# Forming the high part of the row tents on the vector engine: two stacked deformable convolutions on one core

## The chip, the cores and the metric

One NeuronCore of a Trainium2 chip runs the whole program. The metric is device time in microseconds (us). Its engines are called PE (matrix multiply), ACT (ScalarE), DVE (VectorE), POOL (GpSimd) and SP (the queue that issues most DMAs here). Each runs its own instruction stream in order; they wait for each other through semaphores.

## The reference, cut to what matters

```python
def deform(x, w_off, b_off, w, b, masked):
    off = conv3x3(x, w_off) + b_off              # 18 offsets per pixel, and 9 mask values in the second layer
    py, px = base_y + tap_y + off_y, base_x + tap_x + off_x
    val = bilinear(x, py, px)                    # four neighbours, zero outside the image, for each of 9 taps
    if masked: val = val * sigmoid(mask)
    return einsum(val, w) + b
x = x + deform(group_norm(x), ...)               # layer 0; x is (4, 64, 24, 24) float32
x = x + relu(norm(deform(group_norm(x), ..., masked=True)) * gamma + beta)   # layer 1
```

A bilinear weight is a product of two tents, max(0, 1 - |distance|), one over rows and one over columns. The kernel computes both tents for every position of a 5 x 25 patch around the pixel, multiplies them, and applies the result to the transposed image by a matmul.

## The kernel before, in words

Two images are handled at once, so there are four **stages** m: layer 0 for images 0-1 and 2-3 (m = 0, 1), then layer 1 (m = 2, 3). Each stage is cut into three **units** j of 8 image rows, 12 units in all, written (m, j). A tile of a unit has 2 x 192 = 384 columns. Each unit has nine **taps**; the tap number n runs from 0 to 107.

*Per tap.* PE spreads column distances into a bank (job "x", line 904), ACT takes the absolute value into `xa` (line 547), POOL clamps it (line 464), PE spreads the row tent into another bank (job "s", line 896, two matmuls with `ytent` as moving operand), and DVE multiplies the two into `s` (line 724). Then PE samples the image ("windows", line 934), ACT copies the values out (lines 558 to 561), and PE applies the weights ("weighted", line 950).

*Per unit, the row tents.* PE fills a bank with row distances (job "y", line 879). The upper 64 lanes of the 128 repeat the lower 64. ACT writes `ya = |distance|` (`rows`, line 530). DVE writes `yu = min(ya, 1) - 1` (line 700). In layer 1 PE also spreads the mask (line 889) and DVE writes `ym = mask * yu` (line 706). Then the value is split for fp16 matmuls. ACT writes `yh`, an fp16 copy scaled by a 0/1 column `low_y`: zero in lanes 0 to 63, rounded value in lanes 64 to 127 (`y_high`, line 541). DVE writes `ytent = yu - yh` or `ym - yh` in fp16 (`y_low`, line 716): the high part in lanes 0 to 63, the residue in lanes 64 to 127. The tables sum the two on PE.

*The order.* Each engine's stream is one list, made by `program(engine)`. A job has a due number: 18 per unit plus an offset from the tables `UNIT`, `ROW_TENTS`, `LAYER`, `SECOND` and `FIRST`, and the jobs are sorted by it. `ROW_TENTS[0]` is for the first unit of a stage and `ROW_TENTS[1]` for the two others. The row tents are due some 22 to 28 steps ahead of their unit, so they stand between the last taps of the unit before. "split" and "mask split" (lines 505, 522, 670, 677) write the offsets and the mask, quarter by quarter, as high and low fp16 parts. "largest" and "flag" (lines 682 to 690, 869) reduce the largest offset, for a branch that isn't taken with this data.

*The ring.* The banks of x, s, y, mask, norm, xt and flag jobs are four PSUM banks in turn: fill number r waits until fill r - 4 has been taken, by ACT (x, xt, y) or DVE (s, norm, flag, mask). "windows" of a unit also waits until the unit's last s has been taken by DVE (line 925).

Of the kernel before, what the change touches and what calls it, by code (L numbers as in the profile page):

```python
# [7 lines left out]
F32, F16, I32 = mybir.dt.float32, mybir.dt.float16, mybir.dt.int32  # L8
ALU = mybir.AluOpType
ACT = mybir.ActivationFunctionType  # L10
# [6 lines left out]
PAIRS = B // 2  # L17
# [27 lines left out]
YLO = 64  # L45
YROWS = 2 * YLO
# [17 lines left out]
def taps_of(w):  # L64
# [15 lines left out]
}  # L80

ROW_TENTS = [
    {"y": {"PE": -26, "ACT": -27, "DVE": -26}, "mask": {"PE": -25, "DVE": -25}, "y high": {"ACT": -25}, "y low": {"DVE": -23}},
    {"y": {"PE": -28, "ACT": -28, "DVE": -28}, "mask": {"PE": -28, "DVE": -28}, "y high": {"ACT": -25}, "y low": {"DVE": -23}},
]

LAYER = {
# [10 lines left out]
    "flag": {"PE": 1, "DVE": 1},  # L98
}
FIRST = {  # L100
    "largest": {"DVE": -28}, "flag": {"PE": -14, "DVE": -14},
}
FINAL = {
    "final mean": {"DVE": 1, "PE": 1}, "final var": {"DVE": 2, "PE": 2, "POOL": 2},
# [130 lines left out]
def build(nc, x, w_off, w_def, vecs, c_soon, c_late, c_full, c_pos, out):  # L235
    ctx = ExitStack()
    with ctx:
        def sb(name, shape, dt=F32):
            return ctx.enter_context(nc.sbuf_tensor(name, shape, dt))

        def sem(name):
            return ctx.enter_context(nc.semaphore(name))
# [7 lines left out]
        vec = sb("vec", [128, 12])  # L250
# [3 lines left out]
        b_off = [vec[:, l:l + 1] for l in range(LAYERS)]  # L254
        b_def = [vec[:, 2 + l:3 + l] for l in range(LAYERS)]
        gamma, beta = vec[:, 4:5], vec[:, 5:6]
        low_y = vec[0:YROWS, 6:7]
        ident, pair_m, diff_m, block_m = (full[:, 128 * i:128 * (i + 1)] for i in range(4))

        def tables(v):  # L260
# [21 lines left out]
        flag = sb("flag", [1, STAGES], I32)  # L282
# [5 lines left out]
        ya = sb("ya", [YROWS, 2 * UPX])  # L288
        yu = sb("yu", [YROWS, 2 * UPX])
        ym = sb("ym", [YROWS, 2 * UPX])  # L290
        yh = sb("yh", [YROWS, 2 * UPX], F16)
# [6 lines left out]
        y = sb("y", [128, PAIRS, HW])  # L298
# [21 lines left out]
        cleared, warmed, idle_here = sem("cleared"), sem("warmed"), sem("idle_here")  # L320
# [9 lines left out]
        yu_ready, yh_ready, ytent_ready = sem("yu_ready"), sem("yh_ready"), sem("ytent_ready")  # L330
# [14 lines left out]
        def wait_full(eng, name, arg):  # L345

            if (name, arg) in FILL:
                eng.wait_ge(ring_full, FILL[name, arg] + 1)
            else:
                eng.wait_ge(t_full, JOB[name, arg] + 1)  # L350

        def wait_taken(eng, name, arg):

            if name in BY_ACT:
                eng.wait_ge(act_took, ACT_TAKE[name, arg] + 1)
            elif name in BY_DVE:
                eng.wait_ge(dve_took, DVE_TAKE[name, arg] + 1)
            else:
                eng.wait_ge(t_free, JOB[name, arg] + 1)

        def bank(name, arg):

            return ring[:, FILL[name, arg] % RING, :]
# [74 lines left out]
        @block.gpsimd  # L438
        def _(pool):
            nc.gpsimd.memset(idle_x[:, :].bitcast(F32), 0.0).then_inc(idle_here, 1)  # L440
            nc.gpsimd.memset(minus_half[:, :], -0.5).then_inc(cleared, 1)
            for i in range(2):
                nc.gpsimd.memset(pos[i][:, :, :].bitcast(F32), 0.0).then_inc(cleared, 1)
            for i in range(2):
                nc.gpsimd.memset(xpad[i][:, :], 0.0).then_inc(cleared, 1)
            for l in range(LAYERS):
                nc.gpsimd.memset(w_d[l][:, :, :], 0.0).then_inc(cleared, 1)
            for i in range(2):
                nc.gpsimd.memset(msk[i][:, :, :].bitcast(F32), 0.0).then_inc(cleared, 1)
            nc.gpsimd.memset(zeros[:, :], 0.0).then_inc(cleared, 1)  # L450

            def norm(m):
                pool.wait_ge(gvar_ready, m + 1)
                nc.gpsimd.tensor_tensor(rstd[:, m:m + 1], gvar[:, m:m + 1], minus_half[:, :], ALU.pow)\
                    .then_inc(rstd_ready, 1)

            def final_var(p):
                pool.wait_ge(fin_var, p + 1)
                nc.gpsimd.tensor_tensor(fin[:, p, 5:6], fin[:, p, 4:5], minus_half[:, :], ALU.pow).then_inc(fin_rstd, 1)  # L459

            def clamp(n):
                wait_taken(pool, "x", n)
                v = xa[:, n % XA_BUFS, :]
                nc.gpsimd.tensor_scalar(v, v, 1.0, 0.0, ALU.min, ALU.max).then_inc(xu_ready, 1)  # L464

            part = {"x": clamp, "norm": norm, "final var": final_var}
            pool.wait_ge(cleared, 1)
            for name, a in PROGRAM["POOL"]:
                part[name](a)

        @block.scalar
        def _(act):
# [51 lines left out]
            def rows(a):  # L524
                m, j = a
                n = 3 * m + j
                wait_full(act, "y", a)
                if n:
                    act.wait_ge(yu_ready, n)
                nc.scalar.activation(ya[:, :], bank("y", a)[0:YROWS, 0:2 * UPX], ACT.Abs).then_inc(act_took, 1)  # L530

            def y_high(a):
                m, j = a
                n = 3 * m + j
                if n:
                    act.wait_ge(ytent_ready, n)
                if m < PAIRS:
                    act.wait_ge(yu_ready, n + 1)
                else:
                    wait_taken(act, "mask", a)  # L540
                nc.scalar.activation(yh[:, :], (yu if m < PAIRS else ym)[:, :], ACT.Identity, scale=low_y).then_inc(yh_ready, 1)

            def column_distances(n):
                wait_full(act, "x", n)
# [56 lines left out]
            def final_out(p):  # L601
# [2 lines left out]
                    .then_inc(relu_ready, 1)  # L604

            part = {"xt": transposed, "offsets": offsets, "split": split, "sigmoid": sigmoid,
                    "mask split": mask_split, "y": rows, "y high": y_high, "x": column_distances, "values": values,
                    "sums": sums_out, "final out": final_out}
            is_far = {}
            for name, a in PROGRAM["ACT"]:  # L610
# [9 lines left out]
        def _(dve):  # L620
# [81 lines left out]
            def masked(a):  # L702
# [3 lines left out]
                nc.vector.tensor_tensor(ym[:, :], bank("mask", a)[0:YROWS, 0:2 * UPX], yu[:, :], ALU.mult)\  # L706
                    .then_inc(dve_took, 1)

            def y_low(a):
                m, j = a  # L710
                n = 3 * m + j
                dve.wait_ge(yh_ready, n + 1)
                if n >= 2:
                    wait_full(dve, "s", TAPS * (n - 1) - 1)
                d = ytent[n % 2][:, :, :].rearrange("p i c -> p (i c)")
                nc.vector.tensor_tensor(d, (yu if m < PAIRS else ym)[:, :], yh[:, :], ALU.subtract).then_inc(ytent_ready, 1)  # L716
# [85 lines left out]
            def final_out(p):  # L802
# [1 line left out]
                nc.vector.tensor_tensor(res[:, p, :], res[:, p, :], x_mid[:, p, :], ALU.add).then_inc(res_ready, 1)  # L804

            part = {"stats": stats, "aggr": aggr, "norm": norm, "normed": normed, "parts": parts, "split": split,
                    "mask split": mask_split, "largest": largest, "flag": find_far, "y": rows, "mask": masked,
                    "y low": y_low, "s": sampling, "sums": residual, "summed": summed_stats,
                    "final mean": final_mean, "final var": final_var, "final out": final_out}
            is_far = {}  # L810
# [269 lines left out]
```

## Time and profile before

| quantity | value |
|---|---|
| median of 3 runs | 172.09 us (171.88 to 172.75) |
| profiled execution: its own time | 172.25 us |
| profiled execution: span on the core | 170.4 us |
| PE busy | 149.8 us, 88% of the span |
| ACT busy | 106.0 us, 62% |
| DVE busy | 104.5 us, 61% |
| POOL busy | 67.2 us, 39% |
| granted PE clock | 0.989 on average |

The span is the time from the first to the last recorded instruction; the execution's own time is 1.85 us longer. Busy times are sums of instruction durations. Row tents take a small part: 12 each of the instructions of lines 530, 700, 541 and 716, and 6 of line 706.

### The profile page before, as it was taken

What the parts mean: (1) busy time and instruction counts of PE and PEld (TensorE: products, weight loads), DVE (VectorE), ACT (ScalarE), POOL (GpSimd) and SP (SyncE); (2) the same over time, 40 slices, a digit from 0 to 9 for tenths busy, and PEclk for the clock granted to TensorE, in tenths of its full rate; (3) what the DMA queues carried; (4) which work ended last, traced back from release to release, by engine and by line L of the source; (5) the groups of instructions that cost most, each with busy time, mean ns of one, the idle gap of its engine ahead of it and who ended that gap; (6) DMA issues with size and microseconds to landing.
All of it is one profiled execution on the core that took longest, in us unless ns stands there. A gap on an engine that the chain in (4) does not pass through costs nothing.

```text
span 170.4 us, 4578 instructions
## 1 busy us (share of the span) xinstructions
PE 149.8 (88%) x1591; PEld 111.8 (66%) x1591; DVE 104.5 (61%) x244; ACT 106.0 (62%) x242; POOL 67.2 (39%) x129
## 2 busy tenths in 40 slices
PE   7999977999998989996898999996898889999810
PEld 2465634699897766764677876764677667888610
DVE  0526668987665663469986674459976657852041
ACT  3014678889778565479777574579787657854102
POOL 8601355354454443335154542235254435540010
PEclk9999999999999999999999999999999999999995
DMA  5997315200000002520000002510000000010001
GB/s 187 308 265 178 84 32 148 66 2 4 2 0 4 6 2 61 135 52 0 0 0 4 8 0 67 133 49 2 2 0 4 4 2 4 33 42 0 4 2 69
DMA packets 12180, 8.36 MB, mean 49 GB/s; under 512 B 2988, under 2 KB 10988, under 8 KB 12152
## 3 DMA queue, kind: packets, MB, share of 16 engines
q1 hardware_dynamic: 11864, 7.73, 16.2%
q8 instruction: 16, 0.26, 0.7%
q10 hardware_dynamic: 288, 0.27, 0.5%
q14 instruction: 12, 0.10, 0.2%
HBM read 3.31 MB, written 0.59 MB: 23 GB/s over the span
## 4 chain that ended last, share of the span: by engine, by line
PE 64%; issue 15%; DVE 13%; ACT 4%; POOL 1%; POOLq 0%; DVEq 0%; ACTq 0%
PE vb L934 15%; PE ob L950 14%; PE ob L860 11%; PE ring L896 8%; PE ring L904 8%; DVE s L724 6%; PE vb L1025 3%; ACT xa L547 2%; PE ring L848 2%; DVE msk L677 2%; PE ring L879 2%; DVE pos L670 1%; DVE ytent L716 1%; PE ring L838 1%; ACT off L498 1%
## 5 line engine op out<-in xcount | busy, mean ns | idle before, releaser
L464 POOL TENSOR_SCALAR xa<-xa 125x384 f32<-125x384 f32 x108 | 57.9, 543 | 70.1 <-ACT xa L547 69.6
L724 DVE SCALAR_TENSOR_TENSOR s<-xa,ring 125x384 f32<-125x384 f32 x108 | 58.2, 551 | 30.9 <-PE ring L896 26.8
L547 ACT ACTIVATE xa<-ring 125x384 f32<-125x384 f32 x108 | 51.2, 488 | 16.1 <-PE ring L904 15.2
L950 PE MATMUL ob<-val,w_d 128*64 128x192 f32 x432 | 42.6, 326 | 0.7 <-issue 0.7
L904 PE MATMUL ring<-pos,soon 68*64 68x384 f16 x216 | 37.4, 329 | 3.9 <-DVE s L724 3.1
L896 PE MATMUL ring<-ytent,soon 128*64 128x384 f16 x216 | 37.3, 328 | 3.2 <-DVE ytent L716 1.4
L950 PEld LDWEIGHTS ob<-val,w_d 128*64 128x64 f32 x432 | 33.7, 136 | 3.8 <-issue 1.7
L934 PE MATMUL vb<-s,shifted 125*64 125x216 f32 (+2 forms) x352 | 34.4, 314 | 0.1
L934 PEld LDWEIGHTS vb<-s,shifted 125*64 125x64 f32 x352 | 23.8, 136 | 4.3 <-ACT val L561 0.5
L558 ACT ACTIVATE val<-vb 128x432 f32<-128x432 f32 x36 | 19.1, 530 | 8.6 <-PE vb L934 6.9
L896 PEld LDWEIGHTS ring<-ytent,soon 128*64 128x64 f16 x216 | 14.3, 110 | 9.8 <-issue 4.2
L904 PEld LDWEIGHTS ring<-pos,soon 68*64 68x64 f16 x216 | 14.2, 109 | 9.9 <-issue 3.7
L860 PE MATMUL ob<-xpad,w_o 128*64 128x288 f32 x144 | 20.3, 409 | 0.0
L860 PEld LDWEIGHTS ob<-xpad,w_o 128*64 128x64 f32 x144 | 10.3, 136 | 5.3 <-issue 0.9
L934 PE MATMUL vb<-s,blk 125*64 125x216 f32 (+2 forms) x128 | 12.8, 305 | 0.0
L934 PEld LDWEIGHTS vb<-s,blk 125*64 125x64 f32 x128 | 8.2, 136 | 1.4
L670 DVE TENSOR_TENSOR pos<-off_c,off_h 27x288 f16<-27x288 f32 x16 | 8.3, 519 | 0.5
L568 ACT ACTIVATE y<-ob,vec 128x192 f32<-128x192 f32 x6 | 2.5, 420 | 8.6 <-PE ob L950 8.6
L1025 PE MATMUL vb<-idle_x 128*128 128x512 f16 x19 | 6.8, 525 | 1.1 <-POOL idle_x L440 1.1
L560 ACT ACTIVATE val<-vb 128x288 f32<-128x288 f32 x12 | 4.9, 411 | 4.2 <-PE vb L934 4.2
L505 ACT ACTIVATE pos<-off_h 27x288 f16<-27x288 f16 x16 | 7.0, 438 | 0.7 <-DVE off_h L663 0.4
L459 POOL TENSOR_TENSOR fin<-fin,minus_half 128x1 f32<-128x1 f32 x2 | 1.1, 547 | 15.9 <-DVEq L796 15.9
(71 smaller groups left out, 110.6 us busy)
## 6 DMA issues: line engine op xcount, KB each, us to landing
shifted<-blk SPq DMA_DIRECT2D x8, 200.0 KB
shifted<-blk SPq DMA_DIRECT2D x8, 150.0 KB
shifted<-blk SPq DMA_DIRECT2D x8, 100.0 KB
soon<-c_soon SPq DMA_DIRECT2D x1, 640.0 KB, 6.4
x_l<-x SPq DMA_DIRECT2D x2, 288.0 KB, 3.9
w_o<-w_off SPq DMA_DIRECT2D x2, 288.0 KB, 4.0
w_d<-w_def SPq DMA_DIRECT2D x4, 144.0 KB, 3.8
late<-c_late SPq DMA_DIRECT2D x1, 576.0 KB, 7.2
```

The lines of the kernel that those rows point to most:

```text
L464: nc.gpsimd.tensor_scalar(v, v, 1.0, 0.0, ALU.min, ALU.max).then_inc(xu_ready, 1)
L505: nc.scalar.activation(pos[m % 2][0:OFF, i, c], v, ACT.Copy).then_inc(pos_high, 1)
L547: nc.scalar.activation(xa[:, n % XA_BUFS, :], bank("x", n)[0:SPAN, 0:2 * UPX], ACT.Abs).then_inc(act_took, 1)
L558: nc.scalar.activation(d[:, 2 * c:2 * c + 2, :], v, ACT.Copy).then_inc(val_ready, 1)
L670: nc.vector.tensor_tensor(pos[m % 2][LO:LO + OFF, i, c], v, quarter(off_h, q)[0], ALU.subtract).then_inc(pos_low, 1)
L724: nc.vector.scalar_tensor_tensor(out=s[u % 2][:, k // 3:k // 3 + 2 * THIRD, W * k:W * (k + 1)], in0=xa[:, n % XA_BUFS, :].rearrange("q (r ...
L860: last = mm(conv_bank(m)[64 * h:64 * h + 64, 0:HALF], w_o[l][:, t, :], pixels(rows_from(m, 12 * h + t // 3, t % 3, 12), 12), start=t == 0, ...
L896: last = mm(bank("s", n)[64 * d:64 * d + 64, 0:2 * UPX], sel[:, k, 64 * d:64 * d + 64], ytent[u % 2][:, :, :], start=True, stop=True)
L904: last = mm(bank("x", n)[64 * d:64 * d + 64, 0:2 * UPX], ex[0:OFF_LANES, k, 64 * d:64 * d + 64], pos[m % 2][:, :, UPX * j:UPX * (j + 1)], ...
L934: last = mm(vb[64 * i:64 * i + 64, n % 2, SLOT * (w % 2) + W * a:SLOT * (w % 2) + W * b], x_t[:, 64 * i:64 * i + 64], s[u % 2][:, THIRD * ...
L950: last = mm(sums[64 * i:64 * i + 64, 0:UPX], w_d[l][:, t, 64 * i:64 * i + 64], val[u % 2][:, t // 3:t // 3 + THIRD, W * t:W * (t + 1)], st ...
L1025: mm(vb[:, 0, :], idle_x[:, 0:128], idle_x[:, :], start=True, stop=True)
```

## The change

The `y high` job moves from ACT to DVE and writes only lanes 64 to 127. The zeros in lanes 0 to 63 come from one POOL memset at the start. In layer 0 it is computed from `ya` by a tensor_scalar, so that it doesn't read `yu`; in layer 1 it is a copy of `ym`. ACT waits for it before it overwrites `ya`. The due numbers of "y high", "y low" and of the first "largest" change.

```diff
 ROW_TENTS = [
-    {"y": {...}, "mask": {...}, "y high": {"ACT": -25}, "y low": {"DVE": -23}},
-    {"y": {...}, "mask": {...}, "y high": {"ACT": -25}, "y low": {"DVE": -23}},
+    {"y": {...}, "mask": {...}, "y high": {"DVE": -25}, "y low": {"DVE": -24}},
+    {"y": {...}, "mask": {...}, "y high": {"DVE": -26}, "y low": {"DVE": -25}},
 ]
 FIRST = {
-    "largest": {"DVE": -28}, "flag": {"PE": -14, "DVE": -14},
+    "largest": {"DVE": -22}, "flag": {"PE": -14, "DVE": -14},
 }
...
+            nc.gpsimd.memset(yh[:, :].bitcast(F32), 0.0).then_inc(cleared, 1)
...
 (ACT, rows)
+                if n:
+                    act.wait_ge(yh_ready, n)
                 nc.scalar.activation(ya[:, :], bank("y", a)[0:YROWS, 0:2 * UPX], ACT.Abs).then_inc(act_took, 1)
-            def y_high(a):
-                m, j = a
-                n = 3 * m + j
-                if n:
-                    act.wait_ge(ytent_ready, n)
-                if m < PAIRS:
-                    act.wait_ge(yu_ready, n + 1)
-                else:
-                    wait_taken(act, "mask", a)
-                nc.scalar.activation(yh[:, :], (yu if m < PAIRS else ym)[:, :], ACT.Identity, scale=low_y).then_inc(yh_ready, 1)
...
 (DVE)
+            def y_high(a):
+                m, j = a
+                n = 3 * m + j
+                high = slice(YLO, YROWS)
+                dve.wait_ge(cleared, 11)
+                if n:
+                    dve.wait_ge(ytent_ready, n)
+                if m < PAIRS:
+                    ins = nc.vector.tensor_scalar(yh[high, :], ya[high, :], 1.0, 1.0, ALU.min, ALU.subtract)
+                else:
+                    wait_taken(dve, "mask", a)
+                    ins = nc.vector.tensor_copy(yh[high, :], ym[high, :])
+                ins.then_inc(yh_ready, 1)
```

The sorted DVE list around the row tents, from the due numbers ("s8" is the tap's multiply; in units with j = 0 of layer 1 the fourth mask split stands there too):

```
unit    before                                     after
(0,0)   y, largest, y low, s0, s1                  y, y high, y low, s0, largest, s1
(0,1)   y, s7, s8, y low, s9                       y, s7, y high, y low, s8, s9
(1,0)   y, s26, y low, s27                         y, y high, s26, y low, s27
(2,0)   y, mask, mask split, s53, y low            y, mask, y high, mask split, s53, y low
(3,0)   y, mask, mask split, s80, y low            y, mask, y high, mask split, s80, y low
```

Units (0,2), (1,1), (1,2), (2,1), (2,2), (3,1) and (3,2) go like (0,1), with a mask job after y in layer 1.

## Rows read from the trace of the kernel before

**Rows 1.** The page, busy time of each engine (share of the span) and instructions.
```profile
PE 149.8 (88%) x1591; PEld 111.8 (66%) x1591; DVE 104.5 (61%) x244; ACT 106.0 (62%) x242; POOL 67.2 (39%) x129
```

**Rows 2.** Waits of PE: engine line <- released by: us in total, times, longest.
```profile
PE ring L904 <- DVE s L724: 3.1, 3, 1.3
PE ring L879 <- ACT xa L547: 1.8, 5, 0.4
PE ring L896 <- DVE ytent L716: 1.4, 3, 0.5
PE ring L896 <- ACT xa L547: 0.9, 1, 0.9
```

**Rows 3.** Groups of instructions: shapes xcount | busy us, mean ns | idle before <-releaser.
```profile
L700 DVE TENSOR_SCALAR yu<-ya 128x384 f32<-128x384 f32 x12 | 4.7, 388 | 3.0 <-ACT ya L530 2.6
...
L541 ACT ACTIVATE yh<-ym,vec 128x384 f16<-128x384 f32 x6 | 3.7, 614 | 1.3 <-DVE ym L706 1.2
...
L663 DVE TENSOR_SCALAR off_h<-off 128x288 f16<-128x288 f32 x4 | 1.2, 308 | 3.2 <-ACT off L498 3.2
```

**Rows 4.** Timeline of DVE before unit (2,0): start us, us, engine line op.
```profile
82.60 0.48 DVE L700 TENSOR_SCALAR yu<-ya 128x384 f32<-128x384 f32 x1
83.19 0.56 DVE L706 TENSOR_TENSOR ym<-ring,yu 128x384 f32<-128x384 f32 x1
83.78 0.45 DVE L677 TENSOR_TENSOR msk<-sig,sig_h 27x288 f16<-27x288 f32 x1
84.26 0.55 DVE L724 SCALAR_TENSOR_TENSOR s<-xa,ring 125x384 f32<-125x384 f32 x1
84.73 0.55 DVE L716 TENSOR_TENSOR ytent<-ym,yh 128x384 f16<-128x384 f32 x1
```

**Rows 5.** Timeline of PE, where units (2,0) and (3,0) begin.
```profile
85.34 0.35 PE L896 MATMUL ring<-ytent,soon 128*64 128x384 f16 x2 [0.52 <-DVE ytent L716]
...
123.53 0.35 PE L896 MATMUL ring<-ytent,soon 128*64 128x384 f16 x2 [0.43 <-DVE ytent L716]
```

**Rows 6.** Timeline of DVE before unit (0,1).
```profile
26.04 0.36 DVE L700 TENSOR_SCALAR yu<-ya 128x384 f32<-128x384 f32 x1
26.32 1.00 DVE L724 SCALAR_TENSOR_TENSOR s<-xa,ring 125x384 f32<-125x384 f32 x2
27.25 0.55 DVE L716 TENSOR_TENSOR ytent<-yu,yh 128x384 f16<-128x384 f32 x1
...
29.25 0.45 DVE L682 TENSOR_REDUCE omax<-off 128x1 f32<-128x288 f32 x1
```

**Rows 7.** Timeline of PE in the same stretch.
```profile
27.01 0.35 PE L904 MATMUL ring<-pos,soon 68*64 68x384 f16 x2 [0.44 <-DVE s L724]
27.85 0.35 PE L896 MATMUL ring<-ytent,soon 128*64 128x384 f16 x2 [0.49 <-DVE ytent L716]
28.04 0.33 PE L904 MATMUL ring<-pos,soon 68*64 68x384 f16 x2
...
29.75 0.27 PE L869 MATMUL ring<-full,omax 128*1 128x128 f32 x1
```

**Rows 8.** Timeline of DVE before units (0,2) and (1,1).
```profile
36.07 1.20 DVE L724 SCALAR_TENSOR_TENSOR s<-xa,ring 125x384 f32<-125x384 f32 x2
...
55.55 0.56 DVE L724 SCALAR_TENSOR_TENSOR s<-xa,ring 125x384 f32<-125x384 f32 x1 [0.75 <-PE ring L896]
```

**Rows 9.** Timeline of POOL's memsets in the head.
```profile
6.22 0.33 POOL L450 MEMSET zeros<- 1x288 f16 x1
7.28 0.56 POOL L454 TENSOR_TENSOR rstd<-gvar,minus_half 128x1 f32<-128x1 f32 x1 [0.72 <-DVE gvar L643]
```

**Rows 10.** Timeline of ACT after the yh of unit (2,1).
```profile
95.80 0.49 ACT L547 ACTIVATE xa<-ring 125x384 f32<-125x384 f32 x1 [0.98 <-PE ring L904]
```

**Rows 11.** Timeline where a DVE instruction meets a POOL clamp.
```profile
30.50 0.57 POOL L464 TENSOR_SCALAR xa<-xa 125x384 f32<-125x384 f32 x1 [1.02 <-ACT xa L547]
30.75 0.63 DVE L670 TENSOR_TENSOR pos<-off_c,off_h 27x288 f16<-27x288 f32 x1
```

More of the change, by code:

```diff
@@ L82 @@
 ROW_TENTS = [
-    {"y": {"PE": -26, "ACT": -27, "DVE": -26}, "mask": {"PE": -25, "DVE": -25}, "y high": {"ACT": -25}, "y low": {"DVE": -23}},
-    {"y": {"PE": -28, "ACT": -28, "DVE": -28}, "mask": {"PE": -28, "DVE": -28}, "y high": {"ACT": -25}, "y low": {"DVE": -23}},
+    {"y": {"PE": -26, "ACT": -27, "DVE": -26}, "mask": {"PE": -25, "DVE": -25}, "y high": {"DVE": -25}, "y low": {"DVE": -24}},
+    {"y": {"PE": -28, "ACT": -28, "DVE": -28}, "mask": {"PE": -28, "DVE": -28}, "y high": {"DVE": -26}, "y low": {"DVE": -25}},
 ]
@@ L256, in build @@
         gamma, beta = vec[:, 4:5], vec[:, 5:6]
-        low_y = vec[0:YROWS, 6:7]
         ident, pair_m, diff_m, block_m = (full[:, 128 * i:128 * (i + 1)] for i in range(4))
@@ L606, in _ @@
             part = {"xt": transposed, "offsets": offsets, "split": split, "sigmoid": sigmoid,
-                    "mask split": mask_split, "y": rows, "y high": y_high, "x": column_distances, "values": values,
+                    "mask split": mask_split, "y": rows, "x": column_distances, "values": values,
                     "sums": sums_out, "final out": final_out}
@@ L806, in _ @@
             part = {"stats": stats, "aggr": aggr, "norm": norm, "normed": normed, "parts": parts, "split": split,
-                    "mask split": mask_split, "largest": largest, "flag": find_far, "y": rows, "mask": masked,
+                    "mask split": mask_split, "largest": largest, "flag": find_far, "y": rows, "mask": masked, "y high": y_high,
                     "y low": y_low, "s": sampling, "sums": residual, "summed": summed_stats,
```

## The prediction

> **What bounds the kernel now.** I read the busy shares first: PE is busy for 88% of the span, while DVE and ACT stand at 61% and 62% [rows 1]. So an engine's work counts only where PE waits for it. Next I read the waits of PE [rows 2]. Those that touch this change are three waits for a fresh `ytent` (1.4 us), three x fills that wait for DVE to take an s bank (3.1 us), and six fills that wait for ACT to take an x bank (1.8 + 0.9 = 2.7 us). Then I looked at the twelve places where row tents are made, on the timelines. In nine of them PE is in a long run of weighted matmuls and the tent is ready long before it is wanted. In three PE stands still for it: before unit (0,1) [rows 7], (2,0) and (3,0) [rows 5]. The tent of a unit is a relay ACT, DVE, ACT, DVE; the question is which hand-over is late in those three.
>
> **What leaves ACT.** Twelve activations of 0.61 us, 7.4 us in all [rows 3]. ACT waits for PE again a tap or so behind them; the wait of 0.98 us in unit (2,1) [rows 10] stands for the units in the steady part, where ACT is fed by PE. Time given back there only makes such a wait longer: nothing.
>
> **What DVE gets.** Twelve instructions on 64 lanes and 384 columns. The lane count doesn't shorten them: the 27-lane, 288-column msk takes 0.45 us [rows 4], the 128-lane, 384-column ym 0.56 us [rows 4], and the difference goes with the columns. For the six tensor_scalars the nearest row is `yu`, same operation and columns: 0.36 us when undisturbed [rows 6], 0.39 on average, 0.48 at worst [rows 3, 4]. fp16 output costs no more: off_h takes 0.31 us for 288 columns [rows 3]. The six copies have no row of their size. Bounds: 0.31 us (off_h, fewer columns) and 0.56 us (the plain two-operand form). I take 0.36, as for `yu`, since it too has one source in SBUF. So DVE gains 12 x 0.36 = 4.3 us of work, and ends near 109 us, 64%: not a bound by itself.
>
> A dependent DVE instruction starts 0.1 us after its source ends: yu ends at 83.08, ym starts at 83.19 [rows 4]. An independent one starts up to 0.08 us before the end: yu ends at 26.40, s at 26.32 [rows 6].
>
> **Place 1 and 2: units (2,0) and (3,0).** DVE runs yu, ym, msk, s53, ytent with no gap over 0.1 us from 82.60 to 85.28, and PE waits for the end of it: 0.52 us, and 0.43 us in (3,0) [rows 4, 5]. ACT's `yh` isn't late today: y low starts at 84.73, the moment that s53 lets it (84.26 + 0.47), and not when ACT is done. So taking ACT out of the relay gains nothing, and the copy goes into the full chain, ahead of msk. ym ends 83.75; the copy depends on it and runs 83.85 to 84.21; msk follows 0.03 later, at 84.24 in place of 83.78. That is +0.46 us on msk, s53, y low and so on PE. By the bounds of the copy: +0.41 to +0.66. Two units: +0.92 (0.8 to 1.3). Nothing later absorbs it: PE then runs its windows, and each later wait is for work that PE itself feeds.
>
> **Place 3: unit (0,1).** Today: yu 26.04, s7 26.32, s8 26.79 (the second of the pair, one cadence of 0.47 on), y low 27.25 [rows 6]. PE waits for s7 (fill x11, 27.01) and for ytent (s9, 27.85) [rows 7]. After: y high takes the place of s8, 26.79 to 27.15; y low depends on it and starts at 27.25, as today. ytent is not earlier. But s8 now follows it, at 27.72 to 28.27 in place of 26.79 to 27.34. The ring makes x12 wait for s8 (fills 31 and 27): PE can start x12 some 0.14 us after s8 ends, as x11 starts at 27.01 after s7 ended at 26.87 [rows 6, 7]. So x12 goes from 28.04 to 28.41, and s10 and the first windows by the same 0.37. Part of it is recovered: today PE stands still ahead of the flag transpose at 29.75 for the reduction omax, which ends at 29.70 [rows 6, 7]. After, s10 reaches DVE 0.2 us later (its fill follows that of x12 by 0.16 and ends near 28.90, so it starts near 29.02; today it starts 0.46 ahead of omax, at 28.79), omax ends near 29.94 and the transpose starts near 29.98. What stays is +0.24 us (0.1 to 0.4).
>
> **The other nine.** In the seven other units with j > 0 the last s of a unit moves behind y high and y low, by 0.36 + 0.10 + 0.47, about 0.9 us less the gap that was there. (1,1): DVE idles 0.75 us ahead of s35 [rows 8], so y high and y low fit in and s35 moves by 0.1. The tightest is (0,2): s17 starts at 36.72 today (36.07 + 1.20 - 0.55) [rows 8]; after, y high and y low end at 37.55, s17 ends near 38.02, and its bank is wanted by PE at 38.21. It holds by 0.05 us, counting the 0.14. In (1,0) y high falls into a gap of DVE. In (0,0) y low comes earlier, since it no longer waits for ACT, but PE is in a run of conv matmuls and the gain is covered. I take 0 for the nine, from -0.1 to +0.3 together. Moving "largest" of stage 0 behind s0 delays s1 by 0.45 us, in a stretch where DVE then waits for POOL and PE: 0.
>
> **The memset.** POOL's last one ends at 6.55, and the first rstd waits for DVE until 7.28 [rows 9]. One more, no longer than the 0.33 there, ends by 6.9: 0, and 0.1 or 0.2 if something made it start late.
>
> **Sum.** 0.92 + 0.24 = +1.16 us on the profiled execution's 172.25, so 173.4; that execution stands 0.16 above the median of 172.09, so against the median 173.25. I say 173.2. By the bounds: +0.8 to +1.9.
>
> **A rule weighed.** A POOL clamp takes 0.51 us and its neighbour on DVE 0.45; where the two met, pos took 0.63, and ended 0.31 after the clamp [rows 11]. With `yh` gone, ACT takes x55 about 0.9 us sooner (right after its fill), the clamp of it comes near 84.0, during the copy, and msk would find the clamp running: the rival "lock" below. The Trainium skill (SBUF — State Buffer, "Who interferes with whom") says that DVE and GpSimd share one pair of ports, which a fast-mode DVE copy or a two-input DVE operation on the one side and a GpSimd operation on the other take as a whole, the later one blocking until the first ends. By that rule today's order is luck and the change makes three collisions more likely; the row agrees in kind, with 0.18 us lost.
>
> **Rivals.**
> *Lock.* In (2,0) and (3,0) the clamp of the x bank that ACT now takes early waits out the copy, runs, and holds up msk, which then ends 0.2 to 0.3 us later still; at (0,2) a longer y high breaks the 0.05 us of room. For it: rows 11, and yu at 0.48 with a clamp beside it [rows 4]. Against: the order of the two is a matter of 0.1 us. It gives 173.2 + 2 x 0.25 + 0.1 = 173.8.
> *Small.* The copy is short, near 0.31, and the head's 0.24 is absorbed by waits that I took as fixed (PE's order has slack of 0.1 us in many places). Then 2 x 0.3 = +0.6: 172.7, within what can't be told from no change.
> *ACT's pace, the other side.* Six PE waits end with ACT taking an x bank, 2.7 us [rows 2]. If ACT is a little behind throughout, 0.61 us less in every unit shortens each by up to 0.61: 0.6 for the one of 0.9 and all of the 1.8, some 2.4, against +1.16: -1.2, so 170.9. It decides if the x fill ahead of those waits was taken late for lack of ACT. Against: ACT has waited for PE between a yh and the next such wait [rows 10].
>
> **Chances.** Forecast (172.9 to 173.6) 0.45, lock 0.2, small 0.2, ACT's pace 0.15 (in part only, 171.2 to 172.2 more often than whole). What a measurement of this kernel tells from no change is about 0.5%, 0.86 us: slower means over 172.95, faster under 171.2. Slower: 0.4 of the forecast's 0.45 and most of lock, 0.57. Same: small, the rest of the forecast and the weak half of ACT's pace, 0.32. Faster: 0.11. The range of 8 in 10: 171.9 to 174.1.
>
> **What would show it.** Right: in the changed trace DVE's chain ahead of (2,0) and (3,0) reads yu, ym, yh, msk, s, ytent without a gap, the copy near 0.36, and PE's waits for ytent there grow to about 0.98 and 0.89. In the head the x fill behind s9 waits for s8, and the 18 us from 16 to 34 are longer by 0.2 to 0.3. ACT's busy time falls by 7.4 us and its waits for PE grow by as much. Wrong: PE's waits for ytent stay as they are, or the waits that end with ACT's xa shrink.

## The result and the profile after

The changed kernel takes 174.62 us in the median of 13 runs (173.41 to 176.53), the kernel before 172.12 us (171.88 to 173.79). Over the executions within 1.5% of the fastest of their kernel, the ratio is 1.0095, 95% interval 1.006 to 1.0129: slower by 1.6 us, which is 173.7. Forecast were 173.2 us, a range of 171.9 to 174.1 and a chance of 0.57 for slower by over 0.5%. The 173.7 lies in that range, but 0.1 above the band of 172.9 to 173.6 that the forecast itself was given, and next to the 173.8 of the rival lock; the plain median lies above the whole range.

Times of both kernels fall into levels. PE's granted clock explains the upper ones: of the thirteen profiled executions in this document, the seven that stood more than 1 us above their kernel's lowest time had it at half for 3.4 or 10.2 us, between 23 and 35 us after the start, and the six others didn't. In this measurement and in its repetition below, the changed kernel has 12 of 25 executions at its lowest level (173.3 to 173.9) and the others at 174.6 to 176.6; the kernel before has its lowest level at 171.9 to 172.3. The lowest levels differ by 1.6 us too. "Lowest level" below means the cluster of the lowest times of a kernel.

The page of the changed kernel (first line: busy time by engine; second: granted clock of PE in 40 slices of 4.4 us), and below it the two groups of new instructions:

```profile
PE 152.4 (87%) x1591; PEld 113.1 (65%) x1591; DVE 111.0 (64%) x256; ACT 99.9 (57%) x230; POOL 67.9 (39%) x130
...
PEclk9999985599999999999999999999999999999996
...
L711 DVE CAST yh<-ym 64x384 f16<-64x384 f32 x6 | 2.4, 399 | 0.4
L708 DVE TENSOR_SCALAR yh<-ya 64x384 f16<-64x384 f32 x6 | 2.3, 390 | 0.2
```

Against [rows 1], ACT lost 6.1 us of work and DVE gained 6.5: 4.7 us are the twelve new instructions. Most of the rest is instructions that took longer beside one of POOL's clamps: y low took 0.74 us in four units where it never took over 0.56 before, and two mask splits took 0.65 in place of 0.45. Of these, PE waits only for the two mask splits. This profiled execution was one with a clock at half (two slices with a 5), so the timelines of this section are from a second one of the same kernel, "again", whose clock was at half for 3.4 us only, from 28.0 to 31.4 us.

DVE ahead of unit (2,0), the changed kernel, second execution; the answer to [rows 4]:

```profile
84.28 0.48 DVE L691 TENSOR_SCALAR yu<-ya 128x384 f32<-128x384 f32 x1
84.87 0.56 DVE L697 TENSOR_TENSOR ym<-ring,yu 128x384 f32<-128x384 f32 x1
85.56 0.36 DVE L711 CAST yh<-ym 64x384 f16<-64x384 f32 x1
85.95 0.65 DVE L668 TENSOR_TENSOR msk<-sig,sig_h 27x288 f16<-27x288 f32 x1
86.63 0.55 DVE L729 SCALAR_TENSOR_TENSOR s<-xa,ring 125x384 f32<-125x384 f32 x1
87.10 0.55 DVE L721 TENSOR_TENSOR ytent<-ym,yh 128x384 f16<-128x384 f32 x1
```

From ym to y low it is 2.23 us, where it was 1.54. Of the 0.69 more, 0.49 is the copy (msk starts 1.08 after ym, in place of 0.59), and 0.20 is msk itself, which took 0.65 in place of 0.45. ACT and POOL in the same stretch show why: ACT takes x55 right behind its mask splits and 0.17 us after waiting for its fill, the clamp of it starts during the copy and runs on beside msk.

```profile
85.07 0.49 ACT L538 ACTIVATE xa<-ring 125x384 f32<-125x384 f32 x1 [0.17 <-PE ring L909]
...
85.64 0.65 POOL L464 TENSOR_SCALAR xa<-xa 125x384 f32<-125x384 f32 x1 [1.09 <-ACT xa L538]
```

PE of the same execution, where (2,0) and (3,0) begin, the answer to [rows 5]:

```profile
87.70 0.35 PE L901 MATMUL ring<-ytent,soon 128*64 128x384 f16 x2 [1.21 <-DVE ytent L721]
...
126.55 0.35 PE L901 MATMUL ring<-ytent,soon 128*64 128x384 f16 x2 [1.12 <-DVE ytent L721]
```

The waits grew by 0.69 each, from 0.52 and 0.43. In (3,0) the rows read alike: the copy 0.36, msk 0.65, with a clamp that started during the copy.

### The profile page after: what moved, and what is told of

It reads as the page before. It is cut to its first block, busy times and chain, and to the rows that moved or that the text cites. A ratio compares the mean times of both kernels' runs of the same rounds, so it can differ in the third digit from the quotient of the medians.

```text
span 174.7 us, 4579 instructions
## 1 busy us (share of the span) xinstructions
PE 152.4 (87%) x1591; PEld 113.1 (65%) x1591; DVE 111.0 (64%) x256; ACT 99.9 (57%) x230; POOL 67.9 (39%) x130
## 4 chain that ended last, share of the span: by engine, by line
PE 60%; issue 15%; DVE 14%; ACT 4%; DMA 2%; POOL 2%; DVEq 1%; POOLq 0%; ACTq 0%
PE vb L939 15%; PE ob L955 14%; PE ob L865 10%; PE ring L901 8%; PE ring L909 7%; DVE s L729 6%; ACT xa L538 3%; DMA x_l<-x 2%; PE ring L853 2%; DVE msk L668 2%; PE ring L884 2%; DVE pos L661 1%; POOL xa L464 1%; PE ring L843 1%; DVE ym L697 1%
## 5 line engine op out<-in xcount | busy, mean ns | idle before, releaser
L901 PE MATMUL ring<-ytent,soon 128*64 128x384 f16 x216 | 38.8, 341 | 4.6 <-DVE ytent L721 2.3
L909 PE MATMUL ring<-pos,soon 68*64 68x384 f16 x216 | 38.8, 340 | 3.0 <-DVE s L729 2.8
L939 PE MATMUL vb<-s,shifted 125*64 125x216 f32 (+2 forms) x352 | 35.0, 318 | 0.1
L939 PEld LDWEIGHTS vb<-s,shifted 125*64 125x64 f32 x352 | 24.4, 139 | 4.6 <-ACT val L552 0.5
L939 PE MATMUL vb<-s,blk 125*64 125x216 f32 (+2 forms) x128 | 14.2, 332 | 0.0
L939 PEld LDWEIGHTS vb<-s,blk 125*64 125x64 f32 x128 | 9.0, 150 | 1.8 <-issue 0.2
L532 ACT ACTIVATE ya<-ring 128x384 f32<-128x384 f32 x12 | 5.9, 488 | 2.3 <-PE ring L884 1.8
```

The costliest lines, as they stand in the source:

```text
L901: last = mm(bank("s", n)[64 * d:64 * d + 64, 0:2 * UPX], sel[:, k, 64 * d:64 * d + 64], ytent[u % 2][:, :, :], start=True, stop=True)
L909: last = mm(bank("x", n)[64 * d:64 * d + 64, 0:2 * UPX], ex[0:OFF_LANES, k, 64 * d:64 * d + 64], pos[m % 2][:, :, UPX * j:UPX * (j + 1)], ...
L939: last = mm(vb[64 * i:64 * i + 64, n % 2, SLOT * (w % 2) + W * a:SLOT * (w % 2) + W * b], x_t[:, 64 * i:64 * i + 64], s[u % 2][:, THIRD * ...
```

## The experiments

### The changed kernel again

No edit.

> The changed kernel unchanged, for a profile with PE at its full granted clock in the head; in the first profile the clock was at half from 24.7 to 34.6 us. If the added time is the DVE chain alone, an execution with the granted clock at 0.985 or more takes 172.1 + 0.68 x 2 + about 0.25 = 173.7 us, and its waits for ytent before (2,0) and (3,0) are 1.1 and 1.2 us as before. If the lower clock is the cause of the added time, executions at the clock of the kernel before take its time.

Measured: median 174.38 (173.29 to 176.55, 10 runs), ratio 1.0107 (1.0073 to 1.0141), five executions at 173.3 to 173.9. The waits were 1.21 and 1.12. The 1.6 us of the lowest level are there without a lower clock: executions with a mean clock of 0.984 to 0.987, as high as in the kernel before, took 173.3 to 173.9, and none came down to 172.1.

### y high of (2,0) and (3,0) back on ACT

```diff
-        table = ROW_TENTS[j > 0]
+        table = (ACT_TENTS if u in [6, 9] else ROW_TENTS)[j > 0]     # ACT_TENTS: the tables of before
```

> The changed kernel, but with y high of units (2,0) and (3,0) back on ACT, with the due numbers of before; the other ten stay on DVE. Theory DVE chain: the waits for ytent there fall back to 0.52 and 0.43 us, and 1.36 us come back, leaving only the head's share: near 172.4 us in executions at full clock. Rival, cost spread over the ten other units (later last s of a unit, more clamps met): less than half comes back, 173.0 or more. The lower clock in the head, where it comes, stays as often as in the changed kernel.

Measured: median 173.76 (172.07 to 175.29), ratio 1.0033 (0.9993 to 1.0073); lowest level 172.1 to 172.6 with only three of the 12 executions in it, so 1.2 to 1.4 us came back (1.36 expected). Its profile kept the full clock in the head. PE's timeline of it, at s2 (fill after 22 us), unit (0,1), the y fill of (1,1), and units (2,0) and (3,0):

```profile
22.39 0.35 PE L921 MATMUL ring<-ytent,soon 128*64 128x384 f16 x2 [0.88 <-ACT xa L558]
...
28.23 0.35 PE L921 MATMUL ring<-ytent,soon 128*64 128x384 f16 x2 [0.71 <-DVE ytent L741]
28.79 0.35 PE L929 MATMUL ring<-pos,soon 68*64 68x384 f16 x2 [0.20 <-DVE s L749]
...
53.69 0.35 PE L904 MATMUL ring<-pos,soon 68*64 68x384 f16 x2 [0.43 <-ACT xa L558]
...
86.08 0.35 PE L921 MATMUL ring<-ytent,soon 128*64 128x384 f16 x2 [0.53 <-DVE ytent L741]
...
124.25 0.35 PE L921 MATMUL ring<-ytent,soon 128*64 128x384 f16 x2 [0.44 <-DVE ytent L741]
```

The waits are back at 0.53 and 0.44. The kernel before, the same first fill and the y fill of (1,1):

```profile
22.23 0.35 PE L896 MATMUL ring<-ytent,soon 128*64 128x384 f16 x2 [0.88 <-ACT xa L547]
...
52.97 0.35 PE L879 MATMUL ring<-pos,soon 68*64 68x384 f16 x2 [0.43 <-ACT xa L547]
```

The first fill stands 0.16 us later in this kernel, the y fill 0.72 later, so 0.56 us are lost between them. The flag transpose behind unit (0,1) stands at 30.39 (29.75 in the kernel before), so 0.48 of the 0.56 fall in (0,1). The other 0.08 fall in (0,2): there s17 ended at 38.72 and the fill that needs its bank started at 38.87, where the prediction had counted 0.05 us of room.

DVE in the head of the same execution, the answer to [rows 6], with the clamp beside it (POOL):

```profile
26.49 0.54 DVE L749 SCALAR_TENSOR_TENSOR s<-xa,ring 125x384 f32<-125x384 f32 x1
27.06 0.53 DVE L728 TENSOR_SCALAR yh<-ya 64x384 f16<-64x384 f32 x1
27.62 0.56 DVE L741 TENSOR_TENSOR ytent<-yu,yh 128x384 f16<-128x384 f32 x1
28.10 1.16 DVE L749 SCALAR_TENSOR_TENSOR s<-xa,ring 125x384 f32<-125x384 f32 x2
...
26.87 0.51 POOL L471 TENSOR_SCALAR xa<-xa 125x384 f32<-125x384 f32 x1 [0.52 <-ACT xa L558]
```

y high took 0.53, not 0.36: a clamp was running when it started, and it ends 0.21 behind it.

### y high of (0,0) and (0,1) back on ACT

The same edit with units [0, 1], and "largest" of stage 0 back at -28.

> The changed kernel, but with y high of units (0,0) and (0,1) on ACT and the first largest at its old place (the memset stays). Theory: at full clock 0.1 to 0.4 us come back, since s8 no longer stands behind y high and y low; the waits before (2,0) and (3,0) stay at 1.1 and 1.2 us. If the sparser head is what lets PE's clock fall, the executions of 174.7 and 176.5 us become as rare as for the kernel before (2 of 13 above 173.5 there, both near 173.8). Rival, the clock has nothing to do with the head's order: they stay at about half of the executions.

Measured: median 173.43 (172.9 to 176.36, 13 runs), ratio 1.005 (1.0025 to 1.0074); lowest level 172.9 to 173.5, so 0.4 to 0.5 us came back, at or a little over the 0.1 to 0.4 expected. Its profile has PE's waits at (2,0) and (3,0) at 1.21 and 1.12, unchanged. Nine of 13 executions were at that level, against 12 of 25 of the changed kernel and three of 12 with y high of (2,0) and (3,0) on ACT, which has the head of the changed kernel. That leans the way of the theory on the clock and settles nothing: the four others were at 176.2 to 176.4.

### ACT kept as busy as it was

```diff
+                nc.scalar.activation(spare[:, :], steady[:, :], ACT.Copy)    # where yh stood, behind its wait; nobody reads spare
```

> The changed kernel plus twelve ACT activations of 128 x 384 fp16 from a constant tile into a tile that nobody reads, each at the place and behind the wait that yh had. It takes away what ACT gained and leaves DVE's part. Theory lock: the x bank after it is taken late again, the clamp on POOL no longer runs when msk starts, msk takes 0.45 and not 0.65 us, and the DVE chain ym to ytent before (2,0) and (3,0) falls from 2.22 to about 2.03 us; 0.4 us come back in all, 173.3 at full clock. Rival, ACT's relief is worth something elsewhere: the kernel gets slower by up to 0.6 us at each place where ACT is late. Rival, nothing hangs on the clamp: within 0.1 us of the changed kernel.

Measured: median 174.7 (173.12 to 176.52, 12 runs), ratio 1.0088 (1.0053 to 1.0123); lowest level 173.1 to 173.4, on average 0.4 below that of the changed kernel, as the lock theory said. The medians don't show this, since seven of the 12 executions stood above. One of the activations takes 0.52 us, a yh on ACT took 0.61. DVE ahead of (2,0):

```profile
86.53 0.56 DVE L710 TENSOR_TENSOR ym<-ring,yu 128x384 f32<-128x384 f32 x1
87.22 0.36 DVE L724 CAST yh<-ym 64x384 f16<-64x384 f32 x1
87.61 0.45 DVE L681 TENSOR_TENSOR msk<-sig,sig_h 27x288 f16<-27x288 f32 x1
88.09 0.56 DVE L742 SCALAR_TENSOR_TENSOR s<-xa,ring 125x384 f32<-125x384 f32 x1
88.57 0.55 DVE L734 TENSOR_TENSOR ytent<-ym,yh 128x384 f16<-128x384 f32 x1
```

msk is at 0.45 again, and ym to y low at 2.04; PE's waits for ytent are 0.92 and 0.93. In (3,0) msk is at 0.45 too, and its clamp starts behind it. With twelve useless activations on ACT the lowest level came down: what ACT gained was worth less than nothing, because it put a clamp beside msk.

### The order alone, on the kernel before

```diff
-    ..., "y high": {"ACT": -25}, "y low": {"DVE": -23}},      # units with j > 0
+    ..., "y high": {"ACT": -25}, "y low": {"DVE": -25}},
```

> The kernel before with one due number changed: y low of the units with j > 0 at -25 in place of -23, so that it stands ahead of the last s of the unit before, as in the changed kernel; y high stays on ACT. Found since the first runs: in the changed kernel PE reaches the matmul behind unit (3,1)'s register load 0.35 us earlier against its neighbours, in every profile. Theory: the earlier y low does it, because PE's stream stands at its wait for ytent and starts the register load behind it sooner. Then this kernel gains 0.35 us there, loses 0.2 to 0.4 in unit (0,1), where DVE waits for ACT's yh, and ends within 0.2 us of the kernel before. Rival, the 0.35 comes from ACT being free: no gain at (3,1), and 172.4.

Measured: median 171.8 (171.4 to 173.49, 12 runs), ratio 0.9979 (0.9946 to 1.0011); lowest level 171.4 to 171.9, 0.4 below the kernel before. The interval includes 1, so the times alone show no change; the trace shows one. In the changed kernel PE had got through unit (3,1) sooner than before. From the y fill before that unit to the "final mean" matmul behind it, PE of the kernel before, then of the changed kernel ("again"):

```profile
129.59 0.35 PE L879 MATMUL ring<-pos,soon 68*64 68x384 f16 x2 [0.44 <-ACT xa L547]
...
136.74 0.38 PE L1015 MATMUL ob<-fin,full 128*128 128x2 f32 x2 [0.86 <-DVE fin L784]
```

```profile
132.61 0.35 PE L884 MATMUL ring<-pos,soon 68*64 68x384 f16 x2 [0.44 <-ACT xa L538]
...
139.41 0.38 PE L1020 MATMUL ob<-fin,full 128*128 128x2 f32 x2 [0.86 <-DVE fin L789]
```

That is 7.15 and 6.80 us, and it is 6.80 in this kernel too (130.98 to 137.78). So the gain is there with y high on ACT, and comes from y low's place. The weight loads of PE's queue at that place, the kernel before first (loads of s and x fills; start, us), then this kernel:

```profile
133.50 0.15 PEld L896 LDWEIGHTS ring<-ytent,soon 128*64 128x64 f16 x2
134.13 0.14 PEld L904 LDWEIGHTS ring<-pos,soon 68*64 68x64 f16 x2 [0.49 <-issue]
```

```profile
134.89 0.14 PEld L896 LDWEIGHTS ring<-ytent,soon 128*64 128x64 f16 x2
135.06 0.14 PEld L904 LDWEIGHTS ring<-pos,soon 68*64 68x64 f16 x2
```

From the first s load to the next x load it is 0.63 us before and 0.17 here. The register load for the branch stands between the two in PE's stream, behind the wait for `ytent`; with the tent ready sooner it is over when its turn comes. That the register load is what fills the 0.49 is argued from its place in the stream; no run tried it by itself. x12 in unit (0,1) came 0.29 us later than before, in the expected 0.2 to 0.4, but the lowest level doesn't show this loss. Where it is recovered is open: the profiled execution had a half clock from there on, for 3.4 us.

### The mask split out of the chain, on the kernel before

```diff
-    "mask split": {"ACT": (25, 26, 28, 28), "DVE": (23, 24, 26, 29)}
+    "mask split": {"ACT": (25, 26, 28, 28), "DVE": (23, 24, 26, 38)}
```

> The kernel before with the fourth mask split of DVE moved from 29 to 38, behind y low and the flag, where DVE has room. Theory: what stands between ym and ytent on DVE sets PE's start of (2,0) and (3,0). With 0.48 us taken out, y low is bound by ACT's yh (ends 0.70 after ym), and starts 1.31 us after ym does, in place of 1.54: 0.23 us less wait for ytent in each, 171.65. Rival, those waits only hide another: no change.

Measured: median 172.12 (171.45 to 175.04, 12 runs), ratio 0.9985 (0.9948 to 1.0022); lowest level 171.45 to 171.9, 0.3 to 0.4 below the kernel before (0.46 expected). The median shows nothing, since 5 of the 12 executions were above 173 with a mean clock of 0.97 or less. In its profile PE waits for ytent:

```profile
88.15 0.35 PE L896 MATMUL ring<-ytent,soon 128*64 128x384 f16 x2 [0.29 <-DVE ytent L716]
...
126.10 0.35 PE L896 MATMUL ring<-ytent,soon 128*64 128x384 f16 x2 [0.20 <-DVE ytent L716]
```

Each wait is 0.23 us shorter than in the kernel before, as expected.

### Both edits of order

The kernel before with the two edits together, unit (0,1) left as it was.

> The kernel before with both edits of order, but y low of unit (0,1) left where it was. If both add up: 0.46 at (2,0) and (3,0) and 0.35 at (3,1), 171.3 us. If the 0.35 depends on ACT being free, 171.65.

Measured: median 171.31 (170.94 to 174.31, 12 runs), ratio 0.9941 (0.9919 to 0.9964): faster than both kernels, lowest level 170.9 to 171.4. DVE and PE at (2,0):

```profile
82.79 0.56 DVE L708 TENSOR_TENSOR ym<-ring,yu 128x384 f32<-128x384 f32 x1
83.26 0.54 DVE L726 SCALAR_TENSOR_TENSOR s<-xa,ring 125x384 f32<-125x384 f32 x1
84.09 0.56 DVE L718 TENSOR_TENSOR ytent<-ym,yh 128x384 f16<-128x384 f32 x1 [0.28 <-ACT yh L543]
...
84.70 0.35 PE L898 MATMUL ring<-ytent,soon 128*64 128x384 f16 x2 [0.19 <-DVE ytent L718]
```

Now y low waits 0.28 us for ACT: the relay's hand-over to ACT is late only once DVE's own chain is short. ym to y low is 1.30 us, 1.31 expected.

### The copy on DVE, with the mask split out of the chain

The changed kernel with the mask split at 38 and the head as before.

> The changed kernel with the fourth mask split at 38, and y high of (0,0) and (0,1) and the first largest as in the kernel before. y high stays on DVE in ten units, (2,0) and (3,0) among them. Theory: the copy costs there because it stands in a full chain. With the mask split out of it the chain from ym to ytent is ym, copy, s, y low: 0.69 + 0.28 + 0.47 = 1.44 us, 0.1 less than in the kernel before, and no clamp meets a mask split: 171.6 us, with the 0.35 at (3,1). Rival, the copy on DVE costs its 0.5 us wherever it stands: 172.4 or more.

Measured: median 171.81 (171.58 to 175.21, 12 runs), ratio 0.9989 (0.9963 to 1.0014); lowest level 171.6 to 171.8, 0.4 below the kernel before, which is about the gain at (3,1) that it has too.

```profile
83.30 0.56 DVE L717 TENSOR_TENSOR ym<-ring,yu 128x384 f32<-128x384 f32 x1
83.99 0.36 DVE L731 CAST yh<-ym 64x384 f16<-64x384 f32 x1
84.38 0.55 DVE L749 SCALAR_TENSOR_TENSOR s<-xa,ring 125x384 f32<-125x384 f32 x1
84.85 0.55 DVE L741 TENSOR_TENSOR ytent<-ym,yh 128x384 f16<-128x384 f32 x1
```

1.55 us from ym to y low, as in the kernel before, and not the 1.44 expected: in the sum I let s start 0.08 us before the copy ends, and it starts 0.03 behind. PE waits 0.44 in both units. So once the mask split is out of the chain, the copy on DVE costs nothing there against the kernel before. Against the kernel with both edits of order it still costs 0.25 us in each of the two units, and its lowest level is 0.6 us higher.

### Idle matmuls where PE stands still in the head

```diff
+for job, times in ((("s", 2), 3), (("x", 11), 1), (("s", 9), 2)):
+    PROGRAM["PE"].insert(PROGRAM["PE"].index(job), ("idle", times))
```

> The changed kernel with six idle matmuls (128 x 512, 0.22 us each at full clock, results unused) on PE where it stands still in the head: three ahead of s2, one ahead of x11, two ahead of s9. Until now 13 of the 25 executions of the changed kernel came 1 to 3 us above its lowest, and the profiled ones of them had PE's granted clock at half for 3.4 or 10.2 us between 24 and 35 us; for the kernel before it was about one in four. Theory: PE's waits in this stretch are what the clock answers to, and the changed kernel has longer ones. Then the executions stay at the lowest level, 173.4 to 173.9 us, nearly all of them, and the median falls by 1 us. Rival, the falls have another cause: about half of the executions stay above 174.5.

> The kernel before with both edits of order (mask split late, y low early but in unit (0,1)), and the same six idle matmuls. Theory: 171.1 us as without them, and the executions above (5 of 12 there were 0.3 or more above the lowest cluster, one 3.2) go. Rival: the idle matmuls delay the fills behind them, +0.2 to +0.6 us.

Measured, on the changed kernel: median 173.49 (173.33 to 173.74, 6 runs), ratio 1.0087 (1.0072 to 1.0102). None of the six stands above the lowest level, where 13 of 25 did without the idle matmuls, and 5 of 11 executions of the kernel before, on the same chip in the same session, stood at 175.2 to 175.6. The idle matmuls themselves cost nothing that shows. On the kernel with both edits of order: median 171.27 (171.0 to 171.55, 6 runs), ratio 0.9952 (0.9937 to 0.9968). That run says little on the clock in the head, since only one of 12 executions had stood far above without them. Three of its six stood at 171.35 to 171.55 with a mean clock of 0.981 to 0.983; in the profiled one of them the head is at full clock, and the clock is already lower (0.92 on average) from 160 to 164 us, near the end. So that small level stayed.

PE in three stretches of the head (start:end, length, busy, instructions; then granted clock, DMA share, GB/s), the changed kernel without and with them:

```profile
20.00:24.00 4.00, 2.95 (x20) 1.00 0.00 0
24.00:28.00 4.00, 2.73 (x22) 1.00 0.52 138
28.00:32.00 4.00, 3.80 (x33) 0.58 0.45 118
```

```profile
20.00:24.00 4.00, 3.76 (x23) 1.00 0.00 0
24.00:28.00 4.00, 3.59 (x25) 1.00 0.53 141
28.00:32.00 4.00, 3.79 (x49) 1.00 0.45 118
```

Standing still alone doesn't bring a fall, though: the profiled execution of the kernel before was busy for 2.83 and 2.96 us of the first two stretches and kept the full clock, and so did those of three more kernels with nearly the same figures. What decides between the executions of one kernel is open.

### All 128 lanes

```diff
-                    ins = nc.vector.tensor_copy(yh[high, :], ym[high, :])
+                    ins = nc.vector.tensor_scalar(yh[:, :], ym[:, :], low_y, None, ALU.mult)
```

> The changed kernel with y high of layer 1 over all 128 lanes on DVE, as a multiplication by the 0/1 column, in place of the copy over 64 lanes. If lanes cost nothing, one takes 0.36 us as the copy does, and the time is that of the changed kernel within 0.1 us, 173.6 at its lowest cluster. If the 64 lanes saved time, one takes more than 0.5 us and the kernel is 0.3 to 0.8 us slower.

Measured: median 174.68 (173.57 to 176.58, 6 runs), ratio 1.0128 (1.0086 to 1.0171); the two lowest at 173.6 and 173.8.

```profile
85.19 0.42 DVE L712 TENSOR_SCALAR yh<-ym,vec 128x384 f16<-128x384 f32 x1
85.64 0.64 DVE L669 TENSOR_TENSOR msk<-sig,sig_h 27x288 f16<-27x288 f32 x1
```

Twice the lanes and a scalar operand from a tile together cost 0.06 us here, so the 64 lanes of the change saved at most that.

## Why the prediction came out as it did

**The direction and the three places were right, the size and one rival were not.** Nearly all of the cost lies at the three places named; the other 0.08 us lie at (0,2), which the prediction called the tightest. In us, with the terms of the sum beside what the traces show:

| term | forecast | measured | from |
|---|---|---|---|
| (2,0) | 0.46 | 0.69 | wait 0.52 to 1.21 |
| (3,0) | 0.46 | 0.69 | wait 0.43 to 1.12 |
| (0,1) | 0.24 | 0.48 | flag transpose 29.75 to 30.39, less 0.16 |
| (0,2) | 0 | 0.08 | y fill of (1,1) 52.97 to 53.69, less 0.16 and 0.48 |
| (3,1) | 0 | -0.35 | y fill at 129.59 to final mean at 136.74 before (7.15), 132.61 to 139.41 after (6.80) |
| sum | 1.16 | 1.59 | lowest levels: 1.6 |

**Lock was no rival but a part.** I gave it 0.2 beside the forecast; it came with the forecast, in both units and each time the same 0.20 us (0.2 to 0.3 was its price). So 173.7 came out by the forecast's chain and the rival's collision together, and the 0.45 on the forecast without it was misplaced. The step that failed is "the order of the two is a matter of 0.1 us": ACT takes x55 as soon as it is filled, and in both units of both profiled executions the clamp started during the copy. The kernel with dummy activations shows the cause: with ACT loaded again, the clamp comes later and msk is back at 0.45. The rule of the Trainium skill (SBUF — State Buffer, "Who interferes with whom"), that the later of the two engines blocks until the first ends, describes these rows in kind: msk 0.65 beside a clamp and 0.45 without, y high 0.53 and 0.36. In size they fall short of it: if msk had waited for the end of its clamp (86.29) and then taken its whole 0.45, it would have ended at 86.74, and it ended at 86.60. (The clamp beside the yu of 0.48 us, which [rows 4] doesn't show, ran from 82.37 to 82.88.)

**The copy** took 0.36 us, the value taken. Its wait for ym was 0.13 and not 0.10, and with msk 0.03 behind it the step was 0.49 in place of 0.46.

**The head was under-sized.** The mechanism held: x12 waited for s8 (0.20 in PE's row at 28.79), and it came 0.59 later against 0.37 forecast. The term that was mis-sized is y high at 0.36: it took 0.53, since a clamp was running when it started, and it started 0.10 later behind s7 than forecast (y low then followed 0.03 behind it, not 0.10). The order alone made x12 0.29 late. Of the lateness 0.11 was recovered at the flag transpose, where 0.13 was forecast.

**A gain was missed.** The sentence "each later wait is for work that PE itself feeds" overlooked three waits that the view calls "issue", at (1,1), (2,1) and (3,1). With an earlier y low, PE gets through (3,1) 0.35 us sooner. At (1,1) and (2,1) the lead is given back: PE then waits longer for the statistics of the next norm (1.07 us at 62.43 in the changed kernel, 0.45 at 60.77 before).

**ACT's pace** was refuted: the waits that end with ACT's xa stayed at 0.88, 0.43 and 0.44 (only one of 0.29 went, behind the 0.48 lost in (0,1)), and loading ACT again lowered the lowest level. ACT's waits for x fills grew from 15.2 to 23.6 us. Its busy time fell by 6.1 and not by the 7.4 that the prediction named as a sign: the twelve instructions add up to 7.4, but they had partly overlapped with their neighbours (the yh from 83.84 to 84.45, the next xa from 84.36), and busy time counts an overlap once.

**The memset** took 0.25 us on POOL, and the first rstd still waited for DVE behind it: 0, as forecast.

**What was not foreseen** is the clock in the head. It hardly enters the ratio, but the median stands 1 us over the lowest level by it.

## What to carry to other kernels

Before moving work off a half-idle engine, write down which hand-over ends last at each place where the bottleneck waits. Here ACT's wasn't late at the three places, DVE's chain was, and the move lengthened the late one; taking an unrelated 0.45 us instruction out of that chain and making y low due earlier gained 0.6% with no change of engine. An engine set free runs earlier, and what it triggers (here a POOL clamp beside a DVE instruction) can cost more than the time it gained.

## What the runs showed of the hardware

- PE's granted clock fell to 1.2 GHz (half) for 3.4 or 10.2 us in seven of thirteen profiled executions, behind a stretch in which PE stood still often; in "again" it was busy 2.95 and 2.73 us of the two stretches of 4 us before. Other executions with nearly the same busy times kept 2.4 GHz (2.83 and 2.96 in the kernel before). With idle matmuls in the gaps (3.76 and 3.59 us) the clock stayed at 2.4 GHz in the profile, and all six executions of the changed kernel kept to its lowest level, against 12 of 25 without. Whether the changed kernel falls more often than the one before is not settled: 13 of 25 executions stood above the lowest level, against 5 of 11 in one session and about one in four in three others.
- A DVE tensor_tensor of 27 x 288 took 0.65 us beside a POOL clamp and 0.45 without; a DVE tensor_scalar of 64 x 384 took 0.53 and 0.36; a DVE tensor_tensor of 128 x 384 (y low) took 0.74 and 0.55.
- DVE's time for 384 columns: 0.36 us for a cast over 64 lanes, 0.42 us for a multiplication by a column over 128.
